# Gated expert stages: plain fp32 down product, ScalarE rounding, chunks three ahead

## The edit

The four gated stages get a function of their own. The hidden chunk stays fp32 and the down product is one plain fp32 matmul against the unsplit down matrix. ScalarE writes the high part of the up matrices by copies between its silus, and GpSimd their low part by subtraction; the down matrices are not split. The up products run three chunks ahead, in six banks (0 to 5), and the down results have two banks (6 and 7); the first four or six of these ScalarE copies into a stash in SBUF, to be scaled and added later, once the routing weights are in. The router's turn of the weights borrows one pair of the six banks. The expert stage of the fourth layer is as before.

```diff
-def router_programs(chip, st, mode, wr, descending, search):
+def router_programs(chip, st, mode, wr, descending, search, logits_bank=6, turned_bank=6):
...
-    logits = chip.psum[:, 6, 0:TILES * E].rearrange("p (t e) -> p t e", e=E)
-    turned = chip.psum[0:TRIALS * B * E, 6:8, :]
+    logits = chip.psum[:, logits_bank, 0:TILES * E].rearrange("p (t e) -> p t e", e=E)
+    turned = chip.psum[0:TRIALS * B * E, turned_bank:turned_bank + 2, :]
...
+AHEAD = 3
...
+def gated_experts_stage(chip, name, norm, mode, router_name, hidden_dim, up_names, down_name):
+    NC = hidden_dim // P
+    NU = len(up_names)
+    PER = GROUPS * NC
+    CHUNKS = E * PER
+    STEPS = E * GROUPS
+    HB = 4
+    STASHED = 4 if NC == 4 else 6
+    TURN_AT = 5
+    with Stage(chip, name) as st:
+        raw_up = [st.sb(f"raw_up{u}", [P, E, hidden_dim]) for u in range(NU)]
+        raw_down = st.sb("raw_down", [P, E, NC, D])
+        w_up = [[[st.sb(f"w_up{p}{u}_{part}", [P, hidden_dim], F32R) for part in PARTS] for u in range(NU)] for p in range(RING)]
+        xn = [st.sb(f"xn_{part}", [P, TOK], F32R) for part in PARTS]
+        weight = [st.sb(f"weight{e}", [P, TOK]) for e in range(E)]
+        silu = st.sb("silu", [P, AHEAD, GROUP])
+        hidden = st.sb("hidden", [P, HB, GROUP])
+        stash = st.sb("stash", [P, STASHED, GROUP])
+        scaled = st.sb("scaled", [P, 2, GROUP])
...
+        def place_of(k):
+            return (k if k < TURN_AT else k + 1) % AHEAD
+        def up_bank(k, u):
+            return chip.psum[:, 2 * place_of(k) + u, :]
+        turn_place = TURN_AT % AHEAD
+        (route_sync, route_logits, route_turn, route_scalar, route_vector), _, (_, comb_copied) = router_programs(
+            chip, st, mode, wr, descending, None, logits_bank=7, turned_bank=2 * turn_place)
...
+        def down_bank(step):
+            return chip.psum[:, 6 + step % 2, :]
+        def scales_at(j):
+            late, at_half = (j - 2) // NC - 1, (j - 2) % NC
+            steps = []
+            if at_half == 0 and STASHED <= late < STEPS:
+                steps.append(late)
+            if at_half == NC // 2 and 0 <= late - STASHED < STASHED:
+                steps.append(late - STASHED)
+            return steps
+        LAST = CHUNKS + 3
+        scale_order = [step for j in range(LAST) for step in scales_at(j)]
+        def rounded_at(j):
+            e, i = j // PER + 2, j % PER - min(4, PER - 1)
+            if e >= E:
+                return []
+            if PER == 4:
+                return [(e, m) for m in range(NU)] if i == 0 else []
+            return [(e, i)] if 0 <= i < NU else []
+        def lows_at(j):
+            return j // PER + 2 if j % PER == min(6, PER - 1) and j // PER + 2 < E else None
...
+        @block.tensor
+        def _(pe):
+            def ups(k):
+                e, g, c = expert_of(k), group_of(k), k % NC
+                if k == 0:
+                    pe.wait_ge(first_split, NU)
+                elif k % PER == 0:
+                    pe.wait_ge(w_split, e)
+                if e == 0 and c == 0:
+                    pe.wait_ge(x_split, g + 1)
+                if k == TURN_AT - 1 + AHEAD:
+                    pe.wait_ge(comb_copied, 2)
+                elif k >= AHEAD:
+                    pe.wait_ge(hidden_done, k - AHEAD + 2 if TURN_AT <= k < TURN_AT + AHEAD - 1 else k - AHEAD + 1)
+                for u in range(NU):
+                    mm = split_product(pe, up_bank(k, u), [w[:, c * P:(c + 1) * P] for w in w_up[e % RING][u]],
+                                       [x[:, cols_of(g)] for x in xn])
+                mm.then_inc(up_done, 1)
+            def down_product(k):
+                e, c, step = expert_of(k), k % NC, k // NC
+                if k == 0:
+                    wait_matrices(pe, chip, 0, all_in)
+                if c == 0 and step >= 2:
+                    if step - 2 < STASHED:
+                        pe.wait_ge(stashed, step - 1)
+                    else:
+                        pe.wait_ge(scaled_done, scale_order.index(step - 2) + 1)
+                pe.wait_ge(hidden_done, k + 1)
+                mm = pe.matmul(down_bank(step), raw_down[:, e, c, :], hidden[:, k % HB, :], start=(c == 0), stop=(c == NC - 1))
+                mm.then_inc(down_done, 1)
+            route_logits(pe)
+            for k in range(CHUNKS + AHEAD):
+                if k == TURN_AT:
+                    pe.wait_ge(hidden_done, TURN_AT - AHEAD + 1)
+                    route_turn(pe)
+                if k < CHUNKS:
+                    ups(k)
+                if k >= AHEAD:
+                    down_product(k - AHEAD)
+        @block.scalar
+        def _(act):
+            def round_matrix(e, m):
+                p = e % RING
+                if e >= RING and m == 0:
+                    act.wait_ge(down_done, (e - RING + 1) * PER)
+                if m == 0:
+                    wait_matrices(act, chip, e, all_in)
+                return act.copy(w_up[p][m][0][:, :], raw_up[m][:, e, :]).then_inc(w_high, 1)
+            for m in range(NU):
+                round_matrix(0, m)
+            for g in range(GROUPS):
+                act.copy(xn[0][:, cols_of(g)], chip.xnT[:, cols_of(g)]).then_inc(x_high, 1)
+            route_scalar[0](act)
+            for m in range(NU):
+                round_matrix(1, m)
+            for j in range(LAST):
+                if j < CHUNKS:
+                    act.wait_ge(up_done, j + 1)
+                    if j >= AHEAD:
+                        act.wait_ge(hidden_done, j - AHEAD + 1)
+                    act.activation(silu[:, j % AHEAD, :], up_bank(j, 0), ACT.Silu).then_inc(silu_done, 1)
+                if mode == "softmax" and j == 2:
+                    route_scalar[1](act)
+                for e, m in rounded_at(j):
+                    round_matrix(e, m)
+                step = (j - 2) // NC - 1
+                if (j - 2) % NC == 0 and 0 <= step < STASHED:
+                    act.wait_ge(down_done, (step + 1) * NC)
+                    act.copy(stash[:, step, :], down_bank(step)).then_inc(stashed, 1)
+        @block.vector
+        def _(dve):
+            def scale(step):
+                n, e, g = scale_order.index(step), step // GROUPS, step % GROUPS
+                dve.wait_ge(weight_loaded[e], 16)
+                if step < STASHED:
+                    dve.wait_ge(stashed, step + 1)
+                else:
+                    dve.wait_ge(down_done, (step + 1) * NC)
+                if n >= 2:
+                    dve.wait_ge(added, n - 1)
+                dve.tensor_tensor(scaled[:, n % 2, :], stash[:, step, :] if step < STASHED else down_bank(step),
+                                  weight[e][:, cols_of(g)], ALU.mult).then_inc(scaled_done, 1)
+                if n == STEPS - 1:
+                    y = chip.yT[:, cols_of(g)]
+                    dve.wait_ge(scaled_done, STEPS)
+                    dve.wait_ge(added, STEPS - 1)
+                    dve.tensor_tensor(y, y, scaled[:, n % 2, :], ALU.add)
+            for u in range(NU):
+                dve.wait_ge(w_high, u + 1)
+                dve.tensor_tensor(w_up[0][u][1][:, :], raw_up[u][:, 0, :], w_up[0][u][0][:, :].bitcast(F32),
+                                  ALU.subtract).then_inc(first_split, 1)
+            for g in range(GROUPS):
+                dve.wait_ge(x_high, g + 1)
+                dve.tensor_tensor(xn[1][:, cols_of(g)], chip.xnT[:, cols_of(g)], xn[0][:, cols_of(g)].bitcast(F32),
+                                  ALU.subtract).then_inc(x_split, 1)
+            probabilities, first_choice, second_choice, weights, take_turned = route_vector
+            probabilities(dve)
+            for j in range(LAST):
+                if j < CHUNKS:
+                    dve.wait_ge(silu_done, j + 1)
+                    if j >= HB:
+                        dve.wait_ge(down_done, j - HB + 1)
+                    dve.tensor_tensor(hidden[:, j % HB, :], silu[:, j % AHEAD, :], up_bank(j, 1),
+                                      ALU.mult).then_inc(hidden_done, 1)
+                if j == 0:
+                    first_choice(dve)
+                elif j == 1:
+                    second_choice(dve)
+                elif j == 2:
+                    weights(dve)
+                elif j == 3:
+                    take_turned(dve)
+                for step in scales_at(j):
+                    scale(step)
+        @block.gpsimd
+        def _(pool):
+            def lows(e):
+                p = e % RING
+                for u in range(NU):
+                    pool.wait_ge(w_high, e * NU + u + 1)
+                    low = pool.tensor_tensor(w_up[p][u][1][:, :], raw_up[u][:, e, :], w_up[p][u][0][:, :].bitcast(F32), ALU.subtract)
+                low.then_inc(w_split, 1)
+            def add(step):
+                n, g = scale_order.index(step), step % GROUPS
+                y = chip.yT[:, cols_of(g)]
+                pool.wait_ge(scaled_done, n + 1)
+                if n >= 1:
```

(51 more changed lines are left out.)

## What the kernel has to compute

```python
# second layer (hidden width 512)
router_probs = jax.nn.softmax(flat @ Wr, axis=-1)
topk_vals, topk_idx = jax.lax.top_k(router_probs, TOP_K)
topk_vals = topk_vals / jnp.sum(topk_vals, axis=-1, keepdims=True)
combine = jnp.sum(jax.nn.one_hot(topk_idx, N_EXPERTS, dtype=flat.dtype) * topk_vals[..., None], axis=1)
for e in range(N_EXPERTS):
    gated = jax.nn.silu(flat @ Wg[e]) * (flat @ Wu[e])
    output = output + combine[:, e:e + 1] * (gated @ Wd[e])
...
# third layer (hidden width 256): softmax over the two chosen probabilities instead
act_BSEF = jax.nn.silu(gating_BSEF)
fuse_BSEF = act_BSEF * up_BSEF
```

## Where the time went without the edit

| | before |
|---|---|
| median of the runs (range) | 1590.88 us (1581.9 to 1590.98) |
| span of the profiled execution, slowest core | 1598.9 us |
| spans of the eight cores | 1553.0 to 1598.9 us |
| TensorE matmul busy | 1270.6 us (79%) |
| VectorE busy | 1128.4 us (71%) |
| ScalarE busy | 603.3 us (38%) |
| GpSimd busy | 548.5 us (34%) |

### Its profile

One profiled execution on the slowest core, in us unless ns is written; L12 is line 12 of the kernel. 1 busy time (PEld: TensorE's weight loads), 2 busy tenths in 40 slices (PEclk: granted clock), 3 DMA queues, 4 the chain that ended last, 5 costly groups with the idle time before them and its releaser, 6 DMA issues. The chain is left out here.

```text
span 1598.9 us, 20384 instructions; the slowest of 8 cores (1553.0 to 1598.9 us)
## 1 busy us (share of the span) xinstructions
PE 1270.6 (79%) x7076; PEld 981.3 (61%) x7076; DVE 1128.4 (71%) x2143; ACT 603.3 (38%) x1099; POOL 548.5 (34%) x508
## 2 busy tenths in 40 slices
PE   6976989789988989787445557878867896999976
PEld 2644766558866667554344546766546564899965
DVE  2647999775559999898223357569988785665568
ACT  3213222376642222422312233433235673434344
POOL 0204364111115462463012113225745752222143
PEclk9777999878878999898668778888978897999968
DMA  2005200200026000331464443425030201000030
GB/s 76 2 14 158 106 1 0 60 18 2 1 69 196 1 0 1 91 95 37 70 44 39 42 49 49 57 33 176 0 107 1 106 1 60 1 1 1 1 108 4
DMA packets 59782, 75.17 MB, mean 47 GB/s; under 512 B 7128, under 2 KB 41816, under 8 KB 59424
## 3 DMA queue, kind: packets, MB, share of 16 engines
q1 hardware_dynamic: 59680, 73.87, 20.7%
HBM read 73.43 MB, written 0.43 MB: 46 GB/s over the span
## 5 line engine op out<-in xcount | busy, mean ns | idle before, releaser
L839 DVE TENSOR_TENSOR moe_a_hidden_low<-moe_a_full,moe_a_hidden_high 128x512 fp32r<-128x512 f32 x144 | 144.7, 1012 | 19.1 <-ACT moe_a_hidden_high L788 15.5
L2293 DVE SCALAR_TENSOR_TENSOR gla_chunks_decay<-gla_chunks_reach_bc,gla_reach,gla_causal 128x128 f32<-128x128 f32 x128 | 61.0, 546 | 96.4 <-DMA gla_chunks_reach_bc<-reach_rows 74.4
L781 ACT ACTIVATE moe_a_silu<-banks 128x512 f32<-128x512 f32 x96 | 57.5, 599 | 181.2 <-PE banks L1248 179.5
L781 ACT ACTIVATE moe_b_silu<-banks 128x512 f32<-128x512 f32 x96 | 57.5, 599 | 180.8 <-PE banks L1248 177.7
L1246 PE MATMUL banks<-moe_a_xn_high,moe_a_w_up_high 128*128 128x512 f32 x256 | 108.3, 423 | 15.2 <-DVE moe_a_full L831 13.0
L1247 PE MATMUL banks<-moe_a_xn_low,moe_a_w_up_high 128*128 128x512 f32 x256 | 105.3, 411 | 0.0
L1248 PE MATMUL banks<-moe_a_xn_high,moe_a_w_up_low 128*128 128x512 f32 x256 | 104.9, 410 | 0.0
L1246 PE MATMUL banks<-moe_a_hidden_high,moe_a_w_down_high 128*128 128x512 f32 x160 | 72.3, 452 | 36.8 <-DVE moe_a_hidden_low L839 35.5
L1246 PE MATMUL banks<-moe_b_xn_high,moe_b_w_up_high 128*128 128x512 f32 x192 | 80.8, 421 | 13.7 <-DVE moe_b_full L831 12.9
L839 DVE TENSOR_TENSOR moe_b_hidden_low<-moe_b_full,moe_b_hidden_high 128x512 fp32r<-128x512 f32 x96 | 88.6, 922 | 3.3
L933 POOL TENSOR_TENSOR y_features<-y_features,moe_a_scaled 128x512 f32<-128x512 f32 x37 | 51.1, 1390 | 99.9 <-DVE moe_a_scaled L848 99.9
(11 more groups left out here) (486 smaller groups left out, 3680.3 us busy)
## 6 DMA issues: line engine op xcount, KB each, us to landing
moe_a_weight<-weights_by_expert SPq DMA_DIRECT2D x24, 512.0 KB, 9.8
moe_b_weight<-weights_by_expert SPq DMA_DIRECT2D x16, 512.0 KB, 8.5
gla_chunks_reach_bc<-reach_rows SPq DMA_DIRECT2D x8, 1024.0 KB, 24.0
gla_chunks_gained_bc<-gained_rows SPq DMA_DIRECT2D x16, 256.0 KB, 25.5
moe_a_raw_up<-in_moe_up SPq DMA_DIRECT2D x2, 1024.0 KB, 11.2
moe_a_raw_down<-in_moe_down SPq DMA_DIRECT2D x2, 1024.0 KB, 12.8
window_slope<-in_win_slope SPq DMA_DIRECT2D x1, 2048.0 KB, 11.0
moe_b_raw_up<-in_moe_up SPq DMA_DIRECT2D x2, 1024.0 KB, 11.6
```

The costliest lines, as they stand in the source:

```text
L781: act.activation(silu[:, c % 2, :], up[:, c % 2 * 2, :], func).then_inc(silu_done, 1)
L839: dve.tensor_tensor(low, full[:, c % 2, :], high.bitcast(F32), ALU.subtract).then_inc(hidden_done, 1)
L2293: last = dve.scalar_tensor_tensor(decay[:, k, :], reach_bc[:, h, :], reach[:, bass.ds(n, 1), h:h + 1].rearrange("p a h -> p (a h)"), causa ...
```

## A guess before measuring

The prediction took VectorE to bound the gated stages before and TensorE after the change; 42 us from steady chunks plus 1.5 us a stage from starts and ends made 48 us, giving 1543 us, range 1525 to 1567 us.

## Measured

Faster: a run takes 4.5% less time than it did.

The kernel takes 1511.51 us (median of four runs, 1505.93 to 1513.63), against 1586.39 us for the kernel before in its four runs. The ratio is 0.9552 with a 95% interval of 0.9501 to 0.9602: 4.5% faster, some 75 us. In the profiled execution the slowest core's span went from 1598.9 to 1509.7 us.

The account below looks back on a forecast made before the run.

Parts of the forecast that it names:

- TensorE becomes the limit at 2.24 us a chunk: Gated stages, steady part: TensorE limits instead of VectorE, a chunk costing 6 x 0.23 + 0.86 = 2.24 us, not 2.07.
- about 42 us from the steady chunks: Four gated stages: 57 chunks x 0.15 us in each 512-wide stage, 26 x 0.49 in each 256-wide one, 42 us together.
- Starts and ends I put at 1.5 us a stage: Start and end of each gated stage: idle GpSimd beside router steps, two VectorE steps fewer at the last chunk, 1.5 us.
- the low clock at a start counts fully: Start of each gated stage: TensorE still begins at a low clock, which now counts fully; no size of its own.
- The other side that the prediction named: Gated stages: TensorE granted 0.82, 2.73 us a chunk, 512-wide stages lose 39 us, about 1630 us; slower by over 1%: 0.04.

## Review

### Why the prediction was wrong

The prediction said 1543 us, with 1525 to 1567, from 1590.9 us before: 48 us less. The kernel takes 1511.5 us, 75 us less than the 1586.4 us measured beside it. The direction, the mechanism and the steady pace were right, and one term of the sum, the starts and ends of the stages, was sized over four times too small.

**The main cause.** The plain fp32 down product needs no high and low part of the hidden chunk, so that two of VectorE's three big operations a chunk disappear, and VectorE was the limit. With the fp32 down product alone in the kernel before, the four gated stages took 504.7 us, against 569.2 before and 498.6 with the whole change: 64.5 of 70.6 us. With GpSimd's split of the down matrices left running beside it they took 514.7, so that 54.5 us come without any relief of GpSimd.

**Right: TensorE becomes the limit at 2.24 us a chunk.** The prediction added six split passes of 0.23 us and one fp32 product of 0.86. The trace shows the down product every 2.24 us, and TensorE busy for 112 of 112 us. The product is 0.17 us dearer on TensorE than the three passes it replaces, and took 1.6 us of work a chunk off VectorE, which was the limit.

**Right: about 42 us from the steady chunks.** (26 chunks at 0.49 us are 12.7 us, not 12.5, a slip without weight.) Behind the product of chunk 10 the four stages lost 37.4 us, where the prediction's 0.15 and 0.49 us a chunk give 36.5 for the same chunks; it counted four to five chunks more of each stage as steady.

**Wrong: "Starts and ends I put at 1.5 us a stage", 6 us in the sum.** At the measured pace the chunks that the prediction called steady gave about 43 us, an estimate, so that some 27 of the 70.6 us are starts and ends. From the first up product to chunk 10 the stages lost 9.3, 8.5, 4.4 and 6.3 us. The step that failed was to name the router's VectorE steps and GpSimd's idleness and not to price them from the trace, and to give the cast and subtraction of the first chunks no price of their own. The trace of the kernel before has both: in the 20 us from the first up product to chunk 3 of the first 512-wide stage, cast and subtraction of three chunks take 4.3 us of VectorE, and eight 128x64 steps take 0.8 to 1.2 us each where their like, run when GpSimd was idle, take 0.22, 6.4 us in all.

The runs share the starts out. From the first up product to chunk 10 the four stages together took 133.9 us before (medians over the cores); 120.3 us with the fp32 down product while GpSimd went on splitting the down matrices; 111.9 us without that split; 111.0 us with ScalarE's rounding, the stash and the new order too, but two chunks ahead; and 103.5 us with the whole change. Of the last step 3.4 us are not won, since with three chunks ahead one down product a stage moves behind chunk 10. Six extra GpSimd products at each start of the changed kernel brought five of the router's steps back to 1.0 to 1.3 us and cost 3 to 4.5 us a stage. Rounding by ScalarE alone in the kernel before took 5.0 us off the way to chunk 10 of a 512-wide stage.

The Trainium skill (SBUF — State Buffer, "SBUF: two separate sides") says that VectorE and GpSimd share one port pair, that a VectorE operation with two SBUF inputs and a GpSimd operation that reads SBUF lock it against each other, and that the loser blocks until the other is through. The traces agree: the 128x64 product took 224 ns or about the length of a GpSimd product, 1193 and 1254 ns, and operations that read one SBUF input and PSUM kept their length (the 128x512 product of silu and bank took 678 ns before and 687 after). Among the small steps with a single SBUF input the copy grew as well, from 194 to 997 ns, and the reductions did not (220 ns in both).

**Right in kind: the low clock at a start counts fully.** The prediction said that a stage still begins at a low clock, and that with TensorE full this counts. Between 156 and 174 us of the profiled execution the granted clock was 0.86; while it stood at 0.81, chunks came every 2.62 us in place of 2.24, five of them, about 2 us in that stage.

**The other side that the prediction named, a lower granted clock under a full TensorE, did not occur in the profiled execution of the changed kernel:** 1.00 in the steady stretch on all eight cores, with TensorE never idle. It did occur, at 0.81, in the kernel that put cast and subtraction back: a 512-wide chunk took 2.63 us there, where the prediction had worked out 2.73 for 0.82, and the stage 187 to 189 us.

**What the other parts are worth.** The third chunk ahead and its two banks: 3.9 us over four stages, by the run with two ahead; as the starts of the changed kernel had the lower clock, it may be worth more. ScalarE's rounding brings 21.5 us alone in the kernel before; next to the fp32 product little of this is left, since it and all else in the change together add 6.1 us to the 64.5. The two overlap: both shorten the starts. How the last 2 us split between the rounding, the stash and the router's new order was not tried.

### What to carry to other kernels

When the limit is an elementwise engine that prepares operands for a cheaper form of matmul, compare the whole chunk on both engines: a matmul form that costs TensorE 0.17 us more was worth 1.6 us of VectorE work a chunk. Price the start of a stage from its own rows, by the operations that stand ahead of the first chunks, and not by the steady pace. Where small VectorE operations show five times the length of their like, look at what GpSimd does at that moment: a 224 ns step beside a 1.3 us product was 1.2 us long, and on the cores where TensorE was left without work its clock was lower for the next chunks too.

### What the runs showed of the hardware

The granted clock depended on more than TensorE's own load. Busy time and clock of the same 100 us in the kernel that put cast and subtraction back, cores 3, 4, 6 (cores 0 to 2 are like 3, 5 like 4, 7 like 6):

```profile
180.00:280.00 100.00, 100.00 (x306) 67.03 (x305) 87.01 (x128) 28.02 (x49) 26.72 (x21) 0.81 0.00 1
...
180.00:280.00 100.00, 98.96 (x350) 65.11 (x349) 95.26 (x142) 31.46 (x55) 29.84 (x22) 1.00 0.00 1
...
180.00:280.00 100.00, 100.00 (x306) 66.78 (x305) 86.98 (x125) 29.12 (x51) 28.04 (x21) 0.81 0.01 5
```

and in the changed kernel, core 4, where all eight cores show 1.00:

```profile
180.00:270.00 90.00, 90.00 (x322) 60.33 (x321) 35.32 (x53) 28.53 (x49) 26.68 (x21) 1.00 0.00 0
```

TensorE is full in both kernels, which differ in those two VectorE operations only. With VectorE busy for 39% the clock was 1.00 on all cores; with them it was 0.81 on six of eight, where VectorE's share is 87%, and 1.00 on two, where it is 95%. In its second 512-wide stage all eight showed 0.81. One profiled execution of each shows this, and that VectorE's load is the reason is not shown. One pair of rows speaks against it as the only reason: in the changed kernel with six more GpSimd products a stage, core 2 had 0.81 over 50 us of a 256-wide stage with VectorE busy for 42%, while core 4 of the same execution had 1.00 with 50%.

```profile
640.00:690.00 50.00, 50.00 (x154) 33.45 (x153) 21.06 (x32) 15.50 (x30) 21.77 (x20) 0.81 0.15 46
...
640.00:690.00 50.00, 50.00 (x175) 32.57 (x174) 24.97 (x37) 16.89 (x33) 25.06 (x23) 1.00 0.14 45
```

The Trainium skill (TensorE: Matmul & The Clock Gate, "Seeing it yourself") describes a peak-current limit that takes a whole die to 13/16 of the clock once three of its cores run dense matmuls. The 0.81 agrees with that ratio; the changed kernel's 1.00 on all eight cores, and cores 4 and 5 at 1.00 beside 6 and 7 at 0.81 on the same die, do not agree with the rest of it, and the measurement decides.

A 128x512 product with one input in SBUF and one in PSUM keeps its length beside GpSimd (678 and 687 ns), while the 128x512 subtraction with two SBUF inputs has a mean of 967 ns beside GpSimd and takes 690 ns where GpSimd is idle, as at the end of the stage before the change:

```profile
298.67 0.69 DVE L839 TENSOR_TENSOR moe_a_hidden_low<-moe_a_full,moe_a_hidden_high 128x512 fp32r<-128x512 f32 x1
```
